# Cross-attention with 32 heads: score pairs on two row groups, fewer transfers ahead of the first score, the mask clamp on VectorE

### What is the reference?

```python
q = hidden_state @ Wq + bq        # 32 heads of 16
k = encoder_hidden_state @ Wk + bk   # 8 heads of 16
v = encoder_hidden_state @ Wv + bv
scores = jnp.einsum('bkgld,bksd->bkgls', q, k) * scale
scores = scores + encoder_attention_mask[:, :, None, :, :]
attn = jax.nn.softmax(scores, axis=-1)
out = jnp.einsum('bkgls,bksd->bkgld', attn, v)
out = out.transpose(0, 3, 1, 2, 4).reshape(b, l, H)
out = out @ Wo + bo
x = out + hidden_state
# then a layer norm of x
```

### Which lines change?

- The two matmuls of a score pair use different rows of the array: the first half of the keys lies in partitions 0 to 47 of `ks`, the second in 64 to 111, and Q is held in both places. Before, both matmuls of a pair used the same 48 rows.
- `qs` has the same size as before, but holds one chunk, with every head twice, in place of two chunks. There are 6 transfers for each head of Q (before 3) and 6 for each head of K, of half the length (before 3). The later chunks are put in place in two halves of four heads, each when the scores that read its place are done.
- The first score waits for 12 transfers (one head of K, one of Q) rather than 48; the fifth step waits for three heads of Q more, the 17th for one head of K and four of Q more, the 33rd for the rest of K and for the first half of the next Q.
- The clamp of the mask moves from GpSimd to VectorE, ahead of the steps.
- GpSimd splits Wk, Wq and Wv ahead of its constants; TensorE makes the query projection between those of K and of V.
- The parts of K lie in memory that is used again by tiles that are written later in the stage.

```diff
-            qs = sb(own, tag + "_qs", [P, 2, 4, NQ], F32R)
-            ks = sb(own, tag + "_ks", [P, C, NK], F32R)
+            qs = sb(own, tag + "_qs", [P, HEADS, NQ], F32R)
+            ks = sb(own, tag + "_ks", [P, KV, NK // 2], F32R)
...
+            before_norm = ExitStack()
+            kd = Pair(before_norm, tag + "_k", [P, NK])
+            before_norm.close()
...
+            def spread_k(pool, kv, ready):
+                for h in range(2):
+                    for blk, src in enumerate((kd.h, kd.l, kd.h)):
+                        at_ = 64 * h + DH * blk
+                        pool.dma_start(ks[at_:at_ + DH, kv, :],
+                                       src[kv * DH:(kv + 1) * DH, h * 512:(h + 1) * 512]).then_inc(ready, 16)
+
+            def spread_q(pool, u, ready):
+                for h in range(2):
+                    for blk, src in enumerate((qd.h, qd.h, qd.l)):
+                        at_ = 64 * h + DH * blk
+                        pool.dma_start(qs[at_:at_ + DH, u, :], src[u * DH:(u + 1) * DH, :]).then_inc(ready, 16)
...
             def pool_(pool, b):
+                pool.tensor_scalar(bq_s[:, :], cols[:, c_bq:c_bq + C], 0.25, None, ALU.mult)
+                pool.wait_ge(loaded["kv"], b * 32 + 32)
+                split_kv(pool, wk, raw_k)
+                split_q(pool, b, 0)
+                split_kv(pool, wv, raw_v)
                 pool.memset(vd[:, :, :, :], 0.0)
                 pool.memset(fold[:, :], 0.0)
...
                 pool.wait_ge(kq_done, b * KQ + 2)
-                for kv in range(KV):
-                    for blk, src in enumerate((kd.h, kd.l, kd.h)):
-                        at_ = 64 * (kv % 2) + DH * blk
-                        pool.dma_start(ks[at_:at_ + DH, kv // 2, :], src[kv * DH:(kv + 1) * DH, :]
-                                       ).then_inc(ks_ready, 16)
-                for c in range(C):
+                spread_k(pool, 0, first_ready)
+                pool.wait_ge(kq_done, b * KQ + 3)
+                spread_q(pool, 0, first_ready)
+                for u in range(1, 4):
+                    spread_q(pool, u, qs_ready[0])
+                spread_k(pool, 1, ks_ready[0])
+                for u in range(4, HEADS):
+                    spread_q(pool, u, qs_ready[1])
+                split_q(pool, b, 1)
+                for kv in range(2, KV):
+                    spread_k(pool, kv, ks_ready[1])
+                split_o(pool, b, 0)
+                for c in range(1, C):
                     g = b * C + c
                     pool.wait_ge(kq_done, b * KQ + c + 3)
-                    for u in range(HEADS):
-                        for blk, src in enumerate((qd.h, qd.h, qd.l)):
-                            at_ = 64 * (u // 4) + DH * blk
-                            pool.dma_start(qs[at_:at_ + DH, c % 2, u % 4, :], src[u * DH:(u + 1) * DH, :]
-                                           ).then_inc(qs_ready, 16)
-                    if c == 0:
-                        pool.wait_ge(loaded["m"], b * 16 + 16)
-                        for lt in range(LT):
-                            pool.tensor_scalar(mask[:, lt, :], mask[:, lt, :], -1.0e38, None,
-                                               ALU.max).then_inc(mask_ready, 1)
+                    pool.wait_ge(s_full, b * STEPS + c * 32 - 16)
+                    for u in range(4):
+                        spread_q(pool, u, qs_ready[0])
+                    spread_rz(pool, g)
+                    pool.wait_ge(s_full, b * STEPS + c * 32)
+                    for u in range(4, HEADS):
+                        spread_q(pool, u, qs_ready[1])
                     if c + 1 < C:
                         ring_wait(pool, b, ("q", c))
                         split_q(pool, b, c + 1)
...
             def pe_(pe, b):
...
+                pe_kv(pe, b, 0, wk)
                 pe.wait_ge(split["q"], b * C + 1)
                 ring_turn(pe, b, ("q", 0))
                 pe_q(pe, b, 0, range(KC))
+                pe_kv(pe, b, 1, wv)
...
                         if q == 0:
-                            pe.wait_ge(ks_ready, (b + 1) * KV * 3 * 16)
-                        if q % 32 == 0:
-                            pe.wait_ge(qs_ready, (b * C + c + 1) * HEADS * 3 * 16)
+                            pe.wait_ge(first_ready, (b + 1) * 2 * 6 * 16)
+                        elif q == 4:
+                            pe.wait_ge(qs_ready[0], (b * 15 + 3) * 6 * 16)
+                        elif q % 32 == 0:
+                            pe.wait_ge(qs_ready[0], (b * 15 + 3 + 4 * c) * 6 * 16)
+                        elif q % 32 == 16:
+                            pe.wait_ge(qs_ready[1], (b * C + c + 1) * 4 * 6 * 16)
+                        if q == 16:
+                            pe.wait_ge(ks_ready[0], (b + 1) * 6 * 16)
+                        elif q == 32:
+                            pe.wait_ge(ks_ready[1], (b + 1) * 6 * 6 * 16)
                         upto(pe, s_free, n - 1)
-                        p0 = 64 * (u // 4)
                         for h in range(2):
+                            p0 = 64 * h
                             i = pe.matmul(ps[:, 2 * (q % 2) + h, :],
-                                          qs[p0:p0 + 3 * DH, c % 2, u % 4, i_ * P:(i_ + 1) * P],
-                                          ks[p0:p0 + 3 * DH, c, h * 512:(h + 1) * 512],
+                                          qs[p0:p0 + 3 * DH, u, i_ * P:(i_ + 1) * P],
+                                          ks[p0:p0 + 3 * DH, 2 * c + u // 4, :],
                                           start=True, stop=True, skip_group_check=True)
...
                 dve_q(dve, b, 0)
+                dve.wait_ge(loaded["m"], b * 16 + 16)
+                for lt in range(LT):
+                    dve.tensor_scalar(mask[:, lt, :], mask[:, lt, :], -1.0e38, None, ALU.max)
```

More of the change, by code:

```diff
@@ L1143, in grouped @@
             first = ExitStack()
-            kd, vt = Pair(first, tag + "_k", [P, NK]), sb(first, tag + "_vt", [P, NK])
+            vt = sb(first, tag + "_vt", [P, NK])
             raw_k, raw_v = (sb(first, tag + "_raw_" + x, [P, KC, P]) for x in "kv")
@@ L1165, in grouped @@
             split = {k: sem(f"{tag}_split_{k}") for k in ("kv", "q", "o")}
-            mask_ready, made = sem(tag + "_mask_ready"), sem(tag + "_constants_made")
+            made, first_ready = sem(tag + "_constants_made"), sem(tag + "_first_ready")
             pre_full, kq_hi, kq_done, v_done = (sem(tag + x) for x in ("_pre_full", "_kq_hi", "_kq_done", "_v_done"))
-            ks_ready, qs_ready = sem(tag + "_ks_ready"), sem(tag + "_qs_ready")
+            ks_ready, qs_ready = ([sem(f"{tag}_{n}_ready{i}") for i in range(2)] for n in ("ks", "qs"))
             s_full, s_free = sem(tag + "_scores_full"), sem(tag + "_scores_free")
@@ L1223, in sp_, with spread_rz, split_kv, split_o @@
                 barrier(sp, done, b)
+            def spread_k(pool, kv, ready):
[9 more added lines that the diff above has]
+                        pool.dma_start(qs[at_:at_ + DH, u, :], src[u * DH:(u + 1) * DH, :]).then_inc(ready, 16)
+            def spread_rz(pool, n):
+                pool.wait_ge(rz_done, n)
+                pool.tensor_copy(rzx[:, :, :].rearrange("p l (u d) -> p (l u) d", d=DH),
+                                 rz[:, :, :].rearrange("p l u -> p (l u)").unsqueeze(2).broadcast_to(
+                                     [P, LT * HEADS, DH])).then_inc(rzx_done, 1)
+            def split_kv(pool, w, raw):
+                pool.tensor_copy(w.h[:, :, :], raw[:, :, :])
+                pool.drain()
+                pool.tensor_tensor(w.l[:, :, :], raw[:, :, :], as_f32(w.h[:, :, :]), ALU.subtract).then_inc(split["kv"], 1)
+            def split_o(pool, b, c):
+                pool.wait_ge(loaded["o"], (b * C + c) * 16 + 16)
+                pool.tensor_copy(wo.h[:, :], raw_o[:, :])
+                pool.drain()
+                pool.tensor_tensor(wo.l[:, :], raw_o[:, :], as_f32(wo.h[:, :]), ALU.subtract).then_inc(split["o"], 1)
             def split_q(pool, b, c):
@@ L1233, in pool_ @@
             def pool_(pool, b):
+                pool.tensor_scalar(bq_s[:, :], cols[:, c_bq:c_bq + C], 0.25, None, ALU.mult)
[3 more added lines that the diff above has]
+                split_kv(pool, wv, raw_v)
                 pool.memset(vd[:, :, :, :], 0.0)
                 pool.memset(fold[:, :], 0.0)
-                pool.drain()
                 for j in range(4):
+                    pool.drain()
@@ L1238, in pool_ @@
                     pool.tensor_tensor(fold[:, :], fold[:, :], ident[:, 32 * j:32 * j + 32], ALU.add)
-                    pool.drain()
-                pool.tensor_scalar(bq_s[:, :], cols[:, c_bq:c_bq + C], 0.25, None, ALU.mult)
                 pool.drain().then_inc(made, 1)
[L1242 to L1246, removed]
@@ L1247, in pool_ @@
-                split_q(pool, b, 0)
-                pool.wait_ge(kq_done, b * KQ + 2)
-                for kv in range(KV):
```

(26 more changed lines are left out.)

### What does the profiler show before the change?

How to read it: one execution, slowest core, us unless ns; L and a number is a source line. 1 busy time by engine, 2 the same in 40 slices (tenths; PEclk the granted TensorE clock), 3 DMA queues, 4 the chain that set the end, 5 groups by cost and what they waited for, 6 DMA issues and landing times.

```text
span 4719.3 us, 59734 instructions
## 1 busy us (share of the span) xinstructions
PE 4137.2 (88%) x21554; PEld 3102.2 (66%) x21554; DVE 2761.8 (59%) x4220; ACT 2005.7 (42%) x3484; POOL 1078.6 (23%) x996
## 2 busy tenths in 40 slices
PE   6799699997999987897887996999979999878978
PEld 5555388886888865544664554888868888655446
DVE  2377666566666554666424785666565665546664
ACT  2377444333444332564223773344333343225542
POOL 1421223223133223000214212133132232230002
PEclk9899799998999988998987997999989999888989
DMA  1210111011011011000212001011010110210002
GB/s 64 56 19 10 36 34 41 21 36 41 25 41 39 19 54 49 9 2 10 69 64 56 19 10 45 25 41 36 21 41 25 41 41 16 62 41 9 2 11 70
DMA packets 151667, 159.44 MB, mean 34 GB/s; under 512 B 14022, under 2 KB 118667, under 8 KB 151443
## 3 DMA queue, kind: packets, MB, share of 16 engines
q1 hardware_dynamic: 143762, 146.96, 10.3%
q0 software_dynamic: 7680, 9.45, 1.2%
HBM read 144.84 MB, written 2.10 MB: 31 GB/s over the span
## 4 chain that ended last, share of the span: by engine, by line
PE 62%; DVE 15%; issue 9%; ACT 8%; POOL 3%; DVEq 1%; DMA 1%; POOLq 0%; SPq 0%; ACTq 0%
PE ps L146 15%; PE ps L148 14%; PE ps L147 14%; PE ps L1722 3%; DVE w_v_lo L1846 3%; PE ps L1335 3%; PE ps L904 2%; DVE w_mx L1835 2%; ACT w_p L1780 2%; PE ps L1323 2%; PE ps L886 2%; PE ps L916 2%; PE ps L1347 2%; ACT w_v_hi L1772 1%; DVE w_pt_lo L1851 1%
## 5 line engine op out<-in xcount | busy, mean ns | idle before, releaser
L1851 DVE TENSOR_TENSOR w_pt_lo<-ps,w_pt_hi 128x512 fp32r<-128x512 f32 x512 | 351.5, 687 | 195.5 <-ACT w_pt_hi L1787 195.5
L1787 ACT ACTIVATE w_pt_hi<-ps 128x512 fp32r<-128x512 f32 x512 | 298.3, 596 | 336.8 <-PE ps L1722 335.8
L1460 DVE CUSTOM_DVE_ANT_0 g_units<-ps,g_mask 128x1024 f32<-128x1024 f32 x256 | 312.2, 1219 | 143.9 <-PE ps L1323 102.6
L1722 PE MATMUL ps<-ident,w_p 128*128 128x128 f32 x2048 | 315.4, 280 | 71.1 <-DVE w_pt_lo L1851 71.1
L1722 PEld LDWEIGHTS ps<-ident,w_p 128*128 128x128 f32 x2048 | 255.6, 144 | 149.9 <-DVE w_pt_lo L1851 95.4
L1835 DVE TENSOR_REDUCE w_mx<-ps 128x1 f32<-128x1024 f32 x256 | 311.5, 1217 | 50.2 <-PE ps L148 50.2
L1643 POOL CAST w_wo_hi<-w_raw 128x1024 fp32r<-128x1024 f32 x32 | 35.1, 1096 | 1283.0 <-PE ps L148 1283.0
L1407 ACT ACTIVATE g_units<-g_units,g_nmx 128x1024 f32<-128x1024 f32 x256 | 294.4, 1150 | 54.8 <-DVE g_nmx L1460 52.0
L1778 ACT ACTIVATE w_ex<-w_xl,w_nm 128x1 f32<-128x1 f32 x256 | 75.5, 295 | 552.8 <-DVE w_nm L1841 552.8
L1335 PEld LDWEIGHTS ps<-ident,g_units 128*128 128x128 f32 x2048 | 227.9, 145 | 110.8 <-issue 66.9
L1335 PE MATMUL ps<-ident,g_units 128*128 128x128 f32 x2048 | 292.9, 287 | 7.8 <-ACT g_turned L1415 5.9
(11 more groups left out here) (363 smaller groups left out, 10863.7 us busy)
## 6 DMA issues: line engine op xcount, KB each, us to landing
w_raw<-in_L_xattn_wk SPq DMA_DIRECT2D x32, 512.0 KB, 3.5
w_raw<-in_L_xattn_wq SPq DMA_DIRECT2D x32, 512.0 KB, 3.6
w_raw<-in_L_xattn_wv SPq DMA_DIRECT2D x32, 512.0 KB, 3.6
w_raw<-in_L_xattn_wo SPq DMA_DIRECT2D x32, 512.0 KB, 3.6
mlp_raw<-in_L_xattn_w_fc SPq DMA_DIRECT2D x64, 256.0 KB, 2.8
mlp_raw<-in_L_xattn_mlp_w SPq DMA_DIRECT2D x64, 256.0 KB, 2.8
ctx_nat<-in_ctx SPq DMA_DIRECT2D x4, 1024.0 KB, 13.0
g_mask<-in_mask_Bx1xSxS_ff SPq DMA_DIRECT2D x2, 2048.0 KB, 9.6
```

The lines of the kernel that those rows point to most:

```text
L1460: dve.tensor_tensor_reduce(units[:, q % U, :].rearrange("p (h w) -> p h w", h=2), ps[:, 2 * (q % 2):2 * (q % 2) + 2, :], mask[:, q % 4, :] ...
L1722: i = pe.transpose(ps[:, T_BANK + tn % 2, lt * P:(lt + 1) * P], prob[:, u, lt, v * P:(v + 1) * P], ident[:, :])
L1787: act.activation(pt.h[:, x[2] % 4, :], ps[:, T_BANK + tn % 2, :], ACT.Copy).then_inc(t_hi, 1)
L1851: dve.tensor_tensor(pt.l[:, x[2] % 4, :], ps[:, T_BANK + tn % 2, :], as_f32(pt.h[:, x[2] % 4, :]), ALU.subtract).then_inc(t_free, 1)
```

### What were the times without the change?

| | before |
|---|---|
| median of 3 runs | 4720.5 us (4711.0 to 4727.77) |
| the profiled execution's own time | 4721.12 us |
| its span in the trace | 4719.3 us |
| PE (TensorE matmul) busy | 4137.2 us, 88% |
| DVE (VectorE) busy | 2761.8 us, 59% |
| ACT (ScalarE) busy | 2005.7 us, 42% |
| POOL (GpSimd) busy | 1078.6 us, 23% |
| granted TensorE clock, mean | 0.936 of full speed |

### What happened to the run time?

Faster: a run takes 1.7% less time than it did.

| | before | after |
|---|---|---|
| median | 4715.75 us (4 runs, 4710.94 to 4727.77) | 4638.92 us (4 runs, 4632.34 to 4641.57) |
| ratio to before, 95% interval | | 0.9831 [0.9808, 0.9854] |
| the profiled execution's own span | 4719.3 us | 4637.8 us |
| PE busy | 4137.2 us | 4071.2 us |
| POOL busy | 1078.6 us | 1172.4 us |

The change took away 76.8 us by the medians and 81.5 us by the two traces. The whole of it lies in the two executions (one for each batch) of the grouped attention.

The account below looks back on a forecast made before the run. Bounds: GpSimd's transfers and clamps at the attention's start, TensorE's order in the steady stretch, with VectorE's 1.74 us holding steps without the value product. 4720.5 - 39 - 33 = 4648 us, range 4615 to 4688 us.

Parts of the forecast that it names:

- the openings: Start of the attention, once per batch: fewer transfers and moved clamps save 19.6 us per batch, 39 us in all.
- The steps in mid-stage: Steady stretch: overlapping score pairs save up to 0.24 us, taken as 0.13 us mean over 256 steps, 33 us.
- 18 transfers fewer: Ahead of the fifth step: 30 transfers instead of 48, at 0.48 us each, 8.6 us less per batch.
- four mask clamps: Start of the attention: clamps leave GpSimd for VectorE, which idles there while transfers run; 11.0 us less per batch.
- The way to a slower kernel: Six later half-chunk changes per batch: first scores wait 11.5 us for 24 transfers, no pair overlap; 4820 us, held unlikely.

### Why was the prediction right?

The forecast was 4648 us within 4615 to 4688, made of 39 us from the starts of the attention in the two batches (the openings) and 33 us from the steps. Measured were 4638.9 us, from 4715.8: 76.8 us less. VectorE has one score operation in each of the 128 steps of a batch, and their starts, called units here, serve as a clock. In the traces the fifth unit came 18.2 and 18.0 us sooner after the start of the stage, 36 us from the openings; the steps behind it gave 45 us.

- **The main cause.** Two things. The two matmuls of a score pair, on rows 0 to 47 and 64 to 111, run together: the pair takes 0.50 us in place of 0.73. With the pair put back on the same rows, all else kept, the stage took 22.4 us a batch longer (336.9 and 336.8 against 313.8 and 315.1 us) and the kernel 4676.9 us. And the reordered opening starts the fifth step 18 us sooner. It pays for the first: with the row groups kept and all transfers and the clamp again ahead of the first score the kernel took 4714.1 us, ratio 1.0002 [0.9992, 1.0012], no gain at all, since the row groups need 96 transfers of 0.48 us in place of 48. What the reordered opening is worth with single copies of Q, and so 48 transfers, was not run.
- **The steps in mid-stage: right, in mechanism and size.** The prediction took 0.13 us of mean gain for a step, since VectorE's 1.74 us holds the steps without a value product. From the 17th to the 128th unit the gain was 15.3 us in 111 steps, 0.14 us each; a step with the value product went from 2.68 to 2.46 us, and VectorE's pace stayed at 1.74 us. The Trainium skill, "TensorE: Matmul & The Clock Gate", Part 3 on packing small matmuls, states that matmuls on different row groups run at the same time; the trace agrees, with 0.50 us for two where one takes 498 ns.
- **The opening: right in sum, but its terms hold in one order only.** The prediction added 8.6 us for 18 transfers fewer ahead of the fifth step and then 11.0 us for four mask clamps moved to VectorE, 19.6 us a batch; 18.1 us came. In that order both come out: the changed kernel with the clamps still on GpSimd had its fifth unit 7.9 and 8.0 us sooner than before, and the move of the clamps gave 10.3 and 10.0 us more. In the other order they do not: the clamps alone, moved in the kernel before, gave 3 us a batch (4708.4 us), since there the first four steps' own work, 6.7 us, stood behind the transfers as well and the clamps ran at the same time. The transfers then gave 9 us, and 6 us came from the first four steps running beneath the transfers of the next three heads: with the first score made to wait for all 30 transfers the fifth unit came 6.2 and 5.8 us later. The prediction counted the clamps whole without naming this overlap, on which its 11.0 us rest; that much of the good fit is luck.
- **Steps 4 to 16 (counted from 0, the 12 steps between the fifth and the 17th unit): mis-sized, the term that the sum lacked.** At 0.13 us a step they should have given 1.6 us, and they gave 6.8 and 7.5 us. Before, TensorE idled for 17 us ahead of the first score, its granted clock was 0.50 (1.2 GHz) from 184 to 216 us, and it came back to 1.00 (2.4 GHz) at 220.8 us, 16.1 of the 31.3 us that these steps took; after, it was back 3.3 us after the fifth unit. With the clock held up by filler matmuls the steps took 24.4 us on the same rows and 23.4 us on two row groups; without fillers, with the same opening, 31.8 and 24.5 us. So the low clock cost 7.4 us with the pair on the same rows, and 1.1 to 2.3 us with the overlap. It is the row groups that made the difference, and not the shorter idle time: with them and an idle time of 41 us ahead of the first score these steps took 25.2 and 25.1 us, and with the shorter opening but the pair on the same rows 31.8 and 31.7 us. Why the clock comes back sooner with the row groups stays open.
- **The way to a slower kernel did not come.** The prediction's worst case had each half chunk waiting for 24 transfers into the single Q buffer. With the pair on the same rows and all 48 transfers a chunk, the later steps took 270.6 us, against 270.2 before: the doubled transfers and the single buffer stayed beneath the work.

### What carries over to other kernels?

Measure a pace by the event that every step has, relative to the stage's start, rather than by the whole program: here it told 1 us apart where single executions of one kernel scatter by 9 us and more. A cost that overlaps the work behind it counts only with what it adds to that work, and its price changes with the order around it: the same four clamps were worth 3 us before the reordering and 10 us after. When matmuls of few rows are packed onto row groups, count the copies that each group needs, and get the first steps going on the first copies.

### What did the runs show of the hardware?

- The low clock was far dearer without the overlap than with it. With the same opening, TensorE at 1.2 GHz with the pair on the same rows kept that level for about 16 us from the start of the fifth step's work on VectorE; with the pair on two row groups it was back at 2.4 GHz after 3 to 6 us. After an idle time of 41 us it was back after 6 us as well. Two row groups do not make it sure: with the clamps on GpSimd it took 13.5 us in one batch. What of the overlap brings it back sooner is open.
- Two matmuls of 512 columns with 48 rows took 0.50 us on rows 0 to 47 and 64 to 111, and 0.73 us on the same rows, at 2.4 GHz; at 1.2 GHz 0.79 and 1.22 us.
- Filling only the idle gap did not help here: 72 matmuls held the granted clock at 1.00 to 192 us, TensorE was then busy for 6.21 of 8.00 us, and from 200 to 208 us the clock was 0.50; fillers in the first steps too held it at 1.00 throughout.
- A clamp of 128x1024 float32 took 0.69 us on VectorE and 2.76 us on GpSimd. Transfers of 16 rows cost GpSimd 0.48 us each to issue and SyncE about 0.6 us; with part of them issued by SyncE the fifth step came 4 to 5 us sooner.
